# The first threshold of a top-204 search, from moments of the gate probabilities instead of statistics over the gate rows

## The chip, the cores and the metric

The kernel runs on one core of one Trainium2 chip. The metric is the time of one execution on the device in microseconds, the median of three runs. The engines are TensorE (PE), VectorE (DVE), ScalarE (ACT), GpSimd (POOL) and SyncE (SP), each with its own in-order queue; they are ordered among each other by semaphores.

## The reference, cut to what matters

Sixteen images of 192 channels and 32 x 32 pixels go through a clustering layer, an attention layer and a mixture of four experts. Only the gate of the attention matters for the change. For each image there are 1024 tokens:

```python
q, k, v, g = split(x @ W_qkvg + b_qkvg)
attn = softmax(q @ k.T * scale)          # 1024 x 1024
P  = softmax(g @ W_gp)                   # 1024 x 49
gw = P @ P.T                             # 1024 x 1024, the gate
mask = top-204 of each row of gw         # KEEP = int(1024 * 0.2)
attn = attn * mask;  attn /= attn.sum(-1) + 1e-8
out = attn @ v @ W_proj + b_proj
```

So each of the 1024 rows of `gw` needs its 204th largest value.

## The kernel before, in words

An image is held as 8 tiles of 128 tokens. Matrix products are done in float16 with the operands split in a high and a low part; P is scaled by `S_P` = 1024 and held in float32 in `pg`, padded to 128 columns (49 used from column 0 and again from column 64), and `PT_A`, `PT_B`, `PT_L` are float16 parts of its transpose.

After a stage on its own (the clustering layer for all images), the kernel handles image 0 alone, then makes 15 turns; turn i does the tokens, the gate, the search and the attention of image i together with the experts of image i-1. Last come the experts of image 15 alone. The order on each engine is written out by hand.

In `tokens_and_gates` of a turn, TensorE transposes P (L590, 8 transposes into banks 6 and 7), runs steps 3 and 4 of the experts' first product (`up_step`, five matmuls of 512 columns each, L486 to L490), waits for the float16 parts of the transpose (`pt_hi` from ScalarE, L888 and L889; `pt_lo` from VectorE, L1443 and L1444), and makes the 8 tiles of `gw` (four matmuls each, L603 and L604, into banks 0 to 3) with steps 5, 6 and 7 between them. ScalarE copies each tile of `gw` out of PSUM (L898) and does the Gelu of each expert step (L938) and its float16 part (L931); POOL makes the low part (L1044). Step 8 (`EARLY`) uses bank 0 again and first calls `gates_done`, a wait for all eight copies. From there `experts` runs: 8 units of 6 up steps and a `down_proj` of 4 tiles (L619 to L624, banks 6 and 7), each followed on VectorE by L1590.

The search for the 204th value goes on beside the experts. Its first guess is mean + 0.738 standard deviations of each row. VectorE takes the two from the first 512 elements of each row (`bn_stats`, L1450, one for each tile as ScalarE's copy of it arrives; `bn_aggr`, L1453), POOL takes the root (L1062), and VectorE writes threshold, bracket and step width (L1459 to L1465; L1465 releases ScalarE's counting). Then come four shared rounds: VectorE counts 4 tiles (L1490), ScalarE the other 4 (L914), and `search_update` moves every row whose count is more than 3.5 from 200, two times by a Newton step and two times by interpolation. A fifth count of all tiles follows, and the eight largest values below the threshold give the 204th exactly where the count is from 197 to 204 and no tie stands at the place. A tile with a row that isn't settled like this is done by `exact_tile` (L1561 to L1576), in rounds of 8 values (L1567, L1572): VectorE alone, after the experts and before the attention.

Three other places are used for prices below: L426 of the clustering stage, 32 float32 matmuls of 16 columns on 64 columns of weights; L519 to L523, the router, 40 float16 matmuls of 4 columns on 128 columns of weights; and L797, a ScalarE scaling of 49 columns out of PSUM into SBUF.

Of the kernel before, what the change touches and what calls it, by code (L numbers as in the profile page):

```python
# [6 lines left out]
F16 = mybir.dt.float16  # L7
# [7 lines left out]
TOK = SIDE * SIDE  # L15
# [81 lines left out]
def build(nc, x_in, consts, cW1, cb1, cW2, cb2, alpha, beta, Wqkvg, bqkvg, Wproj, bproj, Wgp,  # L97
# [6 lines left out]
    with ctx:  # L104
# [69 lines left out]
        mv2 = sb("mv2", [128, TILES, 2])  # L174
        rstd2 = sb("rstd2", [128, TILES])
        sg = sb("sg", [128, TILES, 2])
        gst = sb("gst", [128, TILES, 6])
        gmv = sb("gmv", [128, TILES, 2])
        gsd = sb("gsd", [128, TILES])

# [40 lines left out]
        def place(ap, at, n):  # L221
# [69 lines left out]
            wT_raw_done wT_raw_ready wprod_done wprod_hi wprod_ready w1_hi w1_lo w2_hi w2_lo small_split b2_moved  # L291
            x_loaded tok_done tok_copied ln1_var rstd1_ready xn_ready proj_added xt_done xt_hi xt_lo q_done q_hi q_lo
            vg_done vg_evac v_hi_done v_lo_done gl_ready p_exp p_ready pt_done pt_hi pt_lo gw_done gw_ready
            gate_stats gate_sd bad_ready bad_reduced
            thr_ready act_counted under_sign under_ready under_used f1_done h_act h_hi_done h_lo_done f2_done y_acc
            sc_done negm_ready e_ready w_masked wt_done wt_hi wt_lo av_done t2_ready
            ot_done out_copied out_stored ln2_var rstd2_ready xn2_ready x2t_done x2t_hi x2t_lo
# [58 lines left out]
        def _(pe):  # L356
# [183 lines left out]
            def tokens_and_gates(i, f):  # L540
# [47 lines left out]
                for b in range(2):  # L588
                    for k in range(4):
                        last = nc.tensor.transpose(PS[:, 6 + b, k * 128:(k + 1) * 128], pg[:, 4 * b + k, :], ident)  # L590
                    last.then_inc(s.pt_done, 1)
                if f is not None:
                    for k in range(SOON, EARLY - len(AMID)):
                        up_step(f, k)
                pe.wait_ge(s.pt_hi, 2 * (i + 1))
                pe.wait_ge(s.pt_lo, 2 * (i + 1))
                for n in range(TILES):
                    if n >= 2:
                        pe.wait_ge(s.gw_ready, TILES * i + n - 1)
                    for b in range(2):  # L600
                        o = PS[:, 2 * (n % 2) + b, :]
                        lhs = PT_A[:, n * 128:(n + 1) * 128]
                        mm(o, lhs, PT_B[:, 512 * b:512 * b + 512], start=True, stop=False)  # L603
                        last = mm(o, lhs, PT_L[:, 512 * b:512 * b + 512], start=False, stop=True)  # L604
                    last.then_inc(s.gw_done, 1)
                    if f is not None and n in AMID:
                        up_step(f, AMID[n])
# [93 lines left out]
            pe.wait_ge(s.small_split, 1)  # L701
            pe.wait_ge(s.b2_moved, 16)
            pe.wait_ge(s.gw_ready, TILES)
            scores(0, 0)
            scores(0, 1)
            attention(0, None, True)

            def turn(i, following):
                def gates_done():
                    pe.wait_ge(s.gw_ready, TILES * (i + 1))  # L710

                def first_scores():
                    pe.wait_ge(s.h_act, STEPS * i)
# [18 lines left out]
        def _(act):  # L732
# [122 lines left out]
            def tokens_and_gates(i, f):  # L855
# [29 lines left out]
                for b in range(2):  # L885
                    act.wait_ge(s.pt_done, 2 * i + b + 1)
                    m = slice(512 * b, 512 * b + 512)
                    nc.scalar.copy(PT_B[:, m], bank(6 + b))  # L888
                    nc.scalar.copy(PT_A[0:64, m], bank(6 + b)[0:64]).then_inc(s.pt_hi, 1)  # L889
                if f is not None:  # L890
                    for k in range(SOON, EARLY - len(AMID)):
                        expert_step(f, k)
# [206 lines left out]
        def _(dve):  # L1099
# [282 lines left out]
            def tokens_and_gates(i, f):  # L1382
# [62 lines left out]
                if f is not None:  # L1445
                    router_weights(f)

                for n in range(TILES):
                    dve.wait_ge(s.gw_ready, TILES * i + n + 1)
                    last = v.bn_stats(gst[:, n, :], gw[:, n, 0:512])  # L1450
                settled(last)
                for n in range(TILES):
                    last = v.bn_aggr(gmv[:, n, :], gst[:, n, :])  # L1453
                last.then_inc(s.gate_stats, 1)
                dve.wait_ge(s.gate_sd, i + 1)
                if f is not None:
# [6 lines left out]
                v.memset(low_end[:, 1, :], float(TOK))  # L1463
                settled(v.memset(high_end[:, 1, :], 0.0))
                v.tensor_scalar(nthr[:, :], thr[:, TILES - ACT_TILES:TILES], -1.0, None, ALU.mult).then_inc(s.thr_ready, 1)  # L1465

            def search_update(r):

# [226 lines left out]
```

## Time and profile before

| what | before |
|---|---|
| median of 3 runs | 3557.72 us |
| lowest and highest | 3556.62 and 3559.61 us |
| the profiled execution | 3557.53 us, of which the span 3555.4 us |
| mean granted TensorE clock | 0.911 of full speed |

The span runs from the first to the last instruction of the profiled execution; 2.1 us of its time lie around it. The clock is given as a share of 2.4 GHz. Idle time is shown in brackets behind an instruction, with what ended it.

### The profile page before, as it was taken

To read this page: it belongs to the slowest core of one execution; us is meant where nothing else is said; L and a number is where in the kernel's file an instruction comes from. 1 tells how busy PE (TensorE), PEld (TensorE's weight loads), DVE (VectorE), ACT (ScalarE), POOL (GpSimd) and SP (SyncE) were. 2 spreads that over 40 slices of the span, in tenths; PEclk is the share of its full clock that TensorE was granted. 3 is DMA by queue.
4 is the path that set the end of the run, shared out by engine and by line. 5 is a ranking of instruction groups with operands and counts; after the bars stand their busy time and mean duration, and the time that the engine had idled before them with its cause. 6 is when DMAs were issued, how large, how long until landed. Compare 5 with 4: busy or idle time off the path is not lost.

```text
span 3555.4 us, 65921 instructions
## 1 busy us (share of the span) xinstructions
PE 2927.1 (82%) x22736; PEld 2070.5 (58%) x22736; DVE 2473.0 (70%) x6101; ACT 2052.0 (58%) x3419; POOL 1349.2 (38%) x1098
## 2 busy tenths in 40 slices
PE   1544878969989897978879799897979899898989
PEld 1423555746656576655656666575756666565757
DVE  5567767767776777767677677767777677767761
ACT  5233745828566583836548384665738385665744
POOL 0011442704435271523516144452616244352614
PEclk9667989989999998989989899999989999999999
DMA  9100000000000000000000000000000000000000
GB/s 208 32 19 1 1 17 5 1 20 1 20 2 19 2 1 20 1 19 2 1 20 1 20 1 20 2 20 2 1 20 1 20 1 20 2 18 3 1 10 10
DMA packets 26228, 52.27 MB, mean 15 GB/s; under 512 B 11505, under 2 KB 15249, under 8 KB 25810
## 3 DMA queue, kind: packets, MB, share of 16 engines
q1 hardware_dynamic: 15056, 40.16, 4.2%
q10 hardware_dynamic: 10754, 7.00, 0.9%
q8 instruction: 205, 3.36, 0.4%
q14 instruction: 213, 1.74, 0.2%
HBM read 33.78 MB, written 13.37 MB: 13 GB/s over the span
## 4 chain that ended last, share of the span: by engine, by line
PE 68%; DVE 11%; issue 8%; ACT 7%; DVEq 4%; DMA 1%; ACTq 1%; POOL 0%; POOLq 0%; SPq 0%
PE PS L624 7%; PE PS L623 7%; PE PS L622 7%; PE PS L486 6%; PE PS L487 6%; PE PS L488 6%; PE PS L489 6%; PE PS L490 6%; PE PS L665 3%; DVEq L1104 3%; PE PS L677 2%; PE PS L679 2%; PE PS L678 2%; ACT gw L898 2%; DVE xn L1314 2%
## 5 line engine op out<-in xcount | busy, mean ns | idle before, releaser
L1044 POOL TENSOR_TENSOR h_lo<-h,h_hi 128x512 f16<-128x512 f32 x768 | 867.2, 1168 | 568.1 <-ACT h_hi L931 568.0
L622 PE MATMUL PS<-W2hl,h_hi 128*128 128x192 f16 x3072 | 755.7, 246 | 0.0
L623 PE MATMUL PS<-W2hl,h_hi 128*128 128x192 f16 x3072 | 755.7, 246 | 0.0
L624 PE MATMUL PS<-W2hl,h_lo 128*128 128x192 f16 x3072 | 755.7, 246 | 0.0
L938 ACT ACTIVATE h<-PS,b_col 128x512 f32<-128x512 f32 x768 | 531.6, 694 | 233.4 <-PE PS L490 147.2
L1590 DVE SCALAR_TENSOR_TENSOR t<-PS,mg,t 128x192 f32<-128x192 f32 x512 | 211.8, 416 | 454.5 <-PE PS L624 348.2
L1490 DVE TENSOR_SCALAR_CACHE_REDUCE scr<-gw,PS 128x1024 f16<-128x1024 f32 x384 | 490.3, 1277 | 7.5
L1039 POOL TENSOR_TENSOR rstd<-rstd,half_exp 128x4 f32<-128x4 f32 x64 | 66.4, 1038 | 1045.3 <-DVE rstd L1308 1045.3
L931 ACT CAST h_hi<-h 128x512 f16<-128x512 f32 x768 | 462.5, 622 | 0.0
L971 ACT ACTIVATE E<-PS,negm 128x1024 f32<-128x1024 f32 x128 | 142.7, 1115 | 364.7 <-DVE negm L1602 364.5
L486 PE MATMUL PS<-X,W1hi 128*128 128x512 f16 x768 | 291.8, 380 | 50.3 <-ACT h L938 28.0
L622 PEld LDWEIGHTS PS<-W2hl,h_hi 128*128 128x128 f16 x3072 | 300.6, 98 | 15.0
L914 ACT ACTIVATE scr<-gw,nthr 128x1024 f16<-128x1024 f32 x256 | 295.3, 1154 | 18.1 <-DVE nthr L1499 8.0
L624 PEld LDWEIGHTS PS<-W2hl,h_lo 128*128 128x128 f16 x3072 | 300.6, 98 | 0.0
L623 PEld LDWEIGHTS PS<-W2hl,h_hi 128*128 128x128 f16 x3072 | 300.6, 98 | 0.0
L487 PE MATMUL PS<-X,W1lo 128*128 128x512 f16 x768 | 291.3, 379 | 0.0
L488 PE MATMUL PS<-X,W1hi 128*128 128x512 f16 x768 | 291.3, 379 | 0.0
L489 PE MATMUL PS<-X,W1st 128*128 128x512 f16 x768 | 291.3, 379 | 0.0
L490 PE MATMUL PS<-X,W1st 128*128 128x512 f16 x768 | 291.3, 379 | 0.0
L677 PE MATMUL PS<-V,WT 128*128 128x192 f16 x1024 | 251.7, 246 | 40.6 <-issue 35.4
L679 PE MATMUL PS<-V,WT 128*128 128x192 f16 x1024 | 251.8, 246 | 0.0
L678 PE MATMUL PS<-V,WT 128*128 128x192 f16 x1024 | 251.7, 246 | 0.0
(354 smaller groups left out, 6388.4 us busy)
## 6 DMA issues: line engine op xcount, KB each, us to landing
x_main<-x SPq DMA_DIRECT2D x16, 512.0 KB, 4.4
out<-o_main SPq DMA_DIRECT2D x16, 512.0 KB, 3.4
gw<-x SPq DMA_DIRECT2D x8, 768.0 KB, 8.3
rem<-x SPq DMA_DIRECT2D x16, 256.0 KB, 4.4
out<-rem SPq DMA_DIRECT2D x16, 256.0 KB, 3.9
E<-x SPq DMA_DIRECT2D x4, 768.0 KB, 9.3
X<-x SPq DMA_DIRECT2D x4, 768.0 KB, 9.9
h_lo<-L_ffn_w ACTq DMA_DIRECT2D x2, 576.0 KB, 6.6
```

Of the source, the lines that this page charges most:

```text
L486: mm(o, lh, rh, start=True, stop=False)
L487: mm(o, ll, rh, start=False, stop=False)
L488: mm(o, lh, rl, start=False, stop=False)
L489: mm(o, lr, rr, start=False, stop=False)
L490: return mm(o, both_rests, rr2, start=False, stop=True)
L622: mm(o, h_hi[:, u % 2, j, tok], W2hl[:, e * HT + j, 0:CH], start=False, stop=False)
L623: mm(o, h_hi[:, u % 2, j, tok], W2hl[:, e * HT + j, CH:2 * CH], start=False, stop=False)
L624: last = mm(o, h_lo[:, u % 2, j, tok], W2hl[:, e * HT + j, 0:CH], start=False, stop=j == HT - 1)
L931: nc.scalar.copy(h_hi[:, u % 2, j, :], h32[:, k % 4, :]).then_inc(s.h_hi_done, 1)
L938: a(h32[:, k % 4, :], bank(up_bank(k)), ACT.Gelu, bias=b1_col[:, e * HT + j:e * HT + j + 1], scale=1.0 / (S_X * S_W)).then_inc(s.h_act, 1)
L1044: g.tensor_tensor(h_lo[:, u % 2, j, :], h32[:, k % 4, :], h_hi[:, u % 2, j, :], ALU.subtract).then_inc(s.h_lo_done, 1)
L1490: settled(v.tensor_scalar(junk[0], gw[:, n, :], thr[:, n:n + 1], None, ALU.is_ge, ALU.add, accum_out=cnt[:, n:n + 1]))
```

## The change

TensorE now forms two moments of P: M, a 49 x 49 matrix that sums p p' over the 1024 tokens (8 matmuls in float32 that accumulate over the tiles), and the sum of p (8 matmuls in float32 with a single column). ScalarE moves them to SBUF as float16 (`moments`, 64 x 50). TensorE multiplies the transposed P with them, one float16 matmul of 50 columns for each tile (`forms`, bank 6). VectorE gets the mean of a row from the last column and the second moment from a product with `pg` and a sum over 49 columns. `bn_stats` and `bn_aggr` are gone. The statistics now cover all 1024 elements of a row and don't need `gw`. There are new waits: ScalarE for `moments_done`, TensorE for `moments_ready` ahead of `forms` and for `gate_stats` in `gates_done` (bank 6), VectorE for `forms_done`, and VectorE for all eight copies of `gw` ahead of its first count.

```diff
@@ TensorE, tokens_and_gates
                     for k in range(4):
                         last = nc.tensor.transpose(PS[:, 6 + b, k * 128:(k + 1) * 128], pg[:, 4 * b + k, :], ident)
                     last.then_inc(s.pt_done, 1)
+                for n in range(TILES):
+                    mm(PS[0:64, 2, 0:GP], pg[:, n, 0:64], pg[:, n, 0:GP], start=n == 0, stop=n == TILES - 1)
+                for n in range(TILES):
+                    last = mm(PS[0:64, 2, GP:GP + 1], pg[:, n, 0:64], one_tile[:, 0:1], start=n == 0, stop=n == TILES - 1)
+                last.then_inc(s.moments_done, 1)
                 if f is not None:
                     for k in range(SOON, EARLY - len(AMID)):
                         up_step(f, k)
                 pe.wait_ge(s.pt_hi, 2 * (i + 1))
                 pe.wait_ge(s.pt_lo, 2 * (i + 1))
+                pe.wait_ge(s.moments_ready, i + 1)
+                for n in range(TILES):
+                    last = mm(PS[:, 6, n * 64:n * 64 + GP + 1], PT_B[0:64, n * 128:(n + 1) * 128], moments[:, :], start=True, stop=True)
+                last.then_inc(s.forms_done, 1)
...
                 def gates_done():
                     pe.wait_ge(s.gw_ready, TILES * (i + 1))
+                    pe.wait_ge(s.gate_stats, i + 1)
@@ ScalarE, tokens_and_gates, behind the copies of the transposed P and ahead of expert step 3
+                act.wait_ge(s.moments_done, i + 1)
+                nc.scalar.mul(moments[:, :], PS[0:64, 2, 0:GP + 1], S_P ** -2).then_inc(s.moments_ready, 1)
@@ VectorE, tokens_and_gates, behind router_weights
-                for n in range(TILES):
-                    dve.wait_ge(s.gw_ready, TILES * i + n + 1)
-                    last = v.bn_stats(gst[:, n, :], gw[:, n, 0:512])
-                settled(last)
-                for n in range(TILES):
-                    last = v.bn_aggr(gmv[:, n, :], gst[:, n, :])
+                dve.wait_ge(s.forms_done, i + 1)
+                forms = bank(6).rearrange("p (n c) -> p n c", n=TILES)
+                prod = scr[:, 0:TILES * GP].rearrange("p (n c) -> p n c", n=TILES)
+                settled(v.tensor_tensor(prod, forms[:, :, 0:GP], pg[:, :, 0:GP], ALU.mult))
+                settled(v.tensor_scalar(gmv[:, :, 0], forms[:, :, GP], S_P ** 2 / TOK, None, ALU.mult))
+                v.tensor_tensor(msq[:, :], gmv[:, :, 0], gmv[:, :, 0], ALU.mult)
+                settled(v.tensor_reduce(gmv[:, :, 1], prod, AX.X, ALU.add))
+                settled(v.scalar_tensor_tensor(gmv[:, :, 1], gmv[:, :, 1], S_P ** 2 / TOK, msq[:, :], ALU.mult, ALU.subtract))
+                last = v.tensor_scalar(gmv[:, :, 1], gmv[:, :, 1], 0.0, None, ALU.max)
                 last.then_inc(s.gate_stats, 1)
...
                 v.tensor_scalar(nthr[:, :], thr[:, TILES - ACT_TILES:TILES], -1.0, None, ALU.mult).then_inc(s.thr_ready, 1)
+                dve.wait_ge(s.gw_ready, TILES * (i + 1))
```

## Rows read from the trace of the kernel before

**Rows 1.** The page: busy time of each engine, share of the span, instructions

```profile
PE 2927.1 (82%) x22736; PEld 2070.5 (58%) x22736; DVE 2473.0 (70%) x6101; ACT 2052.0 (58%) x3419; POOL 1349.2 (38%) x1098
```

**Rows 2.** Two stages of image 6's turn: length, busy time by engine, clock

```profile
1433.00:1445.00 12.00, 10.44 (x47) 4.37 (x47) 10.74 (x30) 11.71 (x16) 5.60 (x5) 1.00 0.00 1
1445.00:1540.00 95.00, 94.98 (x796) 69.01 (x797) 68.54 (x172) 72.69 (x120) 65.04 (x52) 1.00 0.01 1
```

**Rows 3.** Timeline of that turn, VectorE: start, duration, operation, idle before

```profile
1440.62 5.08 DVE L1450 BATCH_NORM_STATS2 gst<-gw 128x6 f32<-128x512 f32 x8 [0.16 <-issue]
...
1450.58 0.16 DVE L1465 TENSOR_SCALAR nthr<-PS 128x4 f32<-128x4 f32 x1
1451.12 0.42 DVE L1590 SCALAR_TENSOR_TENSOR t<-PS,mg,t 128x192 f32<-128x192 f32 x1 [0.37 <-PE PS L624]
```

**Rows 4.** Timeline of that turn, TensorE

```profile
1428.41 1.04 PE L590 MATMUL PS<-cst,pg 128*128 128x128 f32 x8
1429.29 0.38 PE L486 MATMUL PS<-X,W1hi 128*128 128x512 f16 x1
...
1431.23 0.38 PE L490 MATMUL PS<-X,W1st 128*128 128x512 f16 x1
...
1433.09 0.38 PE L603 MATMUL PS<-WT 128*128 128x512 f16 x1 [1.48 <-DVE WT L1444]
...
1445.02 0.39 PE L486 MATMUL PS<-X,W1hi 128*128 128x512 f16 x1 [1.49 <-ACT gw L898]
```

**Rows 5.** Timeline of that turn, ScalarE

```profile
1431.62 0.69 ACT L938 ACTIVATE h<-PS,b_col 128x512 f32<-128x512 f32 x1
...
1434.15 1.93 ACT L898 COPY gw<-PS 128x1024 f32<-128x1024 f32 x2 [0.23 <-PE PS L604]
```

**Rows 6.** Waits of the whole span: who for whom, total us, times, longest

```profile
PE PS L603 <- DVE WT L1444: 24.8, 16, 2.6
...
ACT scr L914 <- DVE nthr L1465: 3.9, 1, 3.9
```

**Rows 7.** One line, L426: records, duration ns min/median/max, first and last start

```profile
L426 PE MATMUL PS<-gw,X x64: 231/267/268, 118.3 to 125.5; 96*64 96x16 f32 x64
```

**Rows 8.** Two stretches (L426; L519 to L523): length, TensorE busy (records), clock

```profile
122.30:125.70 3.40, 3.40 (x33) 0.50 0.00 0
1411.98:1413.10 1.12, 1.12 (x40) 0.50 0.00 0
```

**Rows 9.** One line, L797: an early ScalarE scaling out of PSUM, duration ns min/median/max

```profile
L797 ACT ACTIVATE g_bias<-PS x1: 243/243/243, 59.4 to 59.4; 128x49 f32<-128x49 f32 x1
```

**Rows 10.** Timeline of the turn of image 6, VectorE, a sum over 49 columns

```profile
1421.94 0.56 DVE L1428 TENSOR_REDUCE sg<-gl 128x8 f32<-128x392 f32 x1
```

**Rows 11.** Timeline of image 0, TensorE and ScalarE

```profile
222.63 1.94 PE L590 MATMUL PS<-cst,pg 128*128 128x128 f32 x8 [4.55 <-DVE Q L1414]
227.13 0.59 PE L603 MATMUL PS<-WT 128*128 128x512 f16 x1 [2.56 <-DVE WT L1444]
...
242.33 1.15 ACT L914 ACTIVATE scr<-gw,nthr 128x1024 f16<-128x1024 f32 x1 [3.90 <-DVE nthr L1465]
```

**Rows 12.** One line, L1465, in the turns of images 6 to 9: duration, start

```profile
L1465 DVE TENSOR_SCALAR nthr<-PS x1: 161/161/161, 1450.6 to 1450.6; 128x4 f32<-128x4 f32 x1
...
L1465 DVE TENSOR_SCALAR nthr<-PS x1: 163/163/163, 1669.0 to 1669.0; 128x4 f32<-128x4 f32 x1
...
L1465 DVE TENSOR_SCALAR nthr<-PS x1: 161/161/161, 1883.1 to 1883.1; 128x4 f32<-128x4 f32 x1
...
L1465 DVE TENSOR_SCALAR nthr<-PS x1: 161/161/161, 2085.1 to 2085.1; 128x4 f32<-128x4 f32 x1
```

**Rows 13.** Lines of the exact pass: count, duration, first and last start

```profile
L1567 DVE MAX8 top<-scr x7: 1227/1228/1228, 505.6 to 1768.9; 128x8 f32<-128x1024 f32 x7
L1575 DVE SCALAR_TENSOR_TENSOR gw<-gw,base,scr x4: 1283/1285/1285, 514.4 to 1773.6; 128x1024 f32<-128x1024 f32 x4
```

**Rows 14.** One line, L1461, in all images: duration ns min/median/max

```profile
L1461 DVE TENSOR_SCALAR stepw<-gsd x16: 166/1130/1132, 241.8 to 3288.9; 128x8 f32<-128x8 f32 x16
```

More of the change, by code:

```diff
@@ L176, in build @@
         sg = sb("sg", [128, TILES, 2])
-        gst = sb("gst", [128, TILES, 6])
+        moments = sb("moments", [64, GP + 1], F16)
+        msq = sb("msq", [128, TILES])
         gmv = sb("gmv", [128, TILES, 2])
@@ L293, in build @@
             vg_done vg_evac v_hi_done v_lo_done gl_ready p_exp p_ready pt_done pt_hi pt_lo gw_done gw_ready
-            gate_stats gate_sd bad_ready bad_reduced
+            moments_done moments_ready forms_done gate_stats gate_sd bad_ready bad_reduced
             thr_ready act_counted under_sign under_ready under_used f1_done h_act h_hi_done h_lo_done f2_done y_acc
@@ L703, in _ @@
             pe.wait_ge(s.gw_ready, TILES)
+            pe.wait_ge(s.gate_stats, 1)
             scores(0, 0)
```

## The prediction

> **What bounds the kernel now.** The page comes first: TensorE is busy for 82% of the span, VectorE for 70%, ScalarE for 58% [rows 1]. Those are means over stages, so the question is what waits for what around the gate. The stages of one turn, that of image 6, answer it. From 1445 to 1540 us TensorE has no gap: 94.98 of 95.00 us [rows 2]. In the 12 us before, where the gate rows are made, ScalarE is busy for 11.71 and TensorE for 10.44 [rows 2]: ScalarE sets the pace with the copies of the gate rows and the Gelus of steps 3 to 7, and TensorE's step 8 starts at 1445.02, when the last copy is done [rows 4].
>
> Then the timeline, to see where the statistics lie. VectorE begins them at 1440.62, takes 5.08 us for eight tiles without a wait between them, and releases ScalarE's counting with L1465 at 1450.58, 10.0 us later [rows 3]. The next thing it does, at 1451.12, waits for TensorE (0.37 us, L624), not for itself [rows 3]. The table of waits says the same of the other turns: ScalarE has waited for L1465 just once in the whole span, 3.9 us, and that is image 0 [rows 6, 11]. So in 15 of 16 images the statistics end in time; only in image 0, with no experts to cover them, do they stand on the path.
>
> On TensorE there is one hole beside the change: after the transposes and steps 3 and 4 it waits 1.48 us at 1433.09 for VectorE's low part of the transposed P [rows 4]. It comes once in every image (16 times, 24.8 us in all [rows 6]).
>
> **The change part by part.** *VectorE, removed and added.* Out go 5.08 us of row statistics and eight aggregates. In come two operations on 392 elements (0.56 us each, as L1428 [rows 10]) and four on eight elements (0.16 us, as L1465 [rows 3]), with some 0.3 us of drains, an estimate from the gaps between such rows: 0.56 x 2 + 0.16 x 4 + 0.3 = 2.1 us. They start where the old ones did, at 1440.62, because the router's weights come ahead of them; `gate_stats` then stands at 1442.7. In a turn I cost the gain at nothing: the work that hides the statistics is TensorE's run from 1445.02 to the first product at 1451.12, and VectorE only waits there longer. The new wait for all eight copies ahead of the first count costs nothing either, since that count stands behind L1590 at 1451.12 and the copies end by 1445.02; behind it in VectorE's queue stands only that L1590. Without that cover it would cost what is on show in image 0.
>
> *TensorE, added ahead of steps 3 and 4.* Sixteen float32 matmuls on 64 columns of weights. The nearest row is L426: 32 such matmuls leave 64 records, so two each [rows 7]. In its stretch 32 records start in 3.40 us, 0.106 us each, at a granted clock of 0.50 [rows 8]. Around 1433 the clock is 1.00 [rows 2], so I take half: 32 x 0.053 = 1.70 us. The upper bound is the row as it stands, 3.40 us; the lower one is a block that fits in TensorE's hole.
>
> By the Trainium skill, "FP8 and Floating Point Precision", TensorE Precision Notes, a true float32 matmul takes four passes. Priced by passes alone, 8 x 50 columns x 4 at 2.4 GHz are 0.67 us, and the block would vanish in the hole. The row disagrees: 16 columns in four passes would be 0.05 us at 1.2 GHz, and L426 shows 0.21 a matmul [rows 8]; the row decides.
>
> *TensorE, added ahead of the gate products.* Eight float16 matmuls. The router's forty take 1.12 us at clock 0.50 [rows 8], 0.028 each: 8 x 0.028 = 0.22 us, from 0.1 (halved) to 0.4 (doubled, for their 50 columns).
>
> *What this delays.* Steps 3 and 4 are ten matmuls; the first starts at 1429.29, the tenth at 1431.23 [rows 4], so 0.216 us apart, and the next could have followed at 1431.45. The gate products began at 1433.09 [rows 4]: the slack is 1.64 us. Now they begin 1.70 + 0.22 - 1.64 = 0.28 us later. `moments_ready` isn't late: ScalarE's copies of the transposed P end where step 3's Gelu began, at 1431.62 [rows 5], the block ends at 1429.29 + 1.70 = 1430.99, and the scaling of 49 columns takes 0.24 us [rows 9], so 1431.9; TensorE asks for it at 1433.15. ScalarE doesn't lose the 0.24: it must now wait for step 3 in any case, which ends 1.70 us later than before. Queued behind ScalarE's new wait are those Gelus and the copies. Its first copy had 0.23 us of idle time before it, waiting for TensorE [rows 5]; it has it again, and comes 0.28 later, as do all eight, step 8, and everything up to 1540. TensorE has no gap there that could give the time back [rows 2]. So a turn gets 0.28 us longer, and 15 turns 4.2 us. At the lower bound the block fits and 0.1 us is left: 1.5 us. At the upper, 3.40 + 0.22 - 1.64 = 1.98: 30 us.
>
> *The wait for `gate_stats` ahead of step 8.* It is there at 1442.7 and step 8 comes at 1445.3: 2.6 us to spare, nothing. POOL's root, released earlier, only moves forward in POOL's queue, ahead of the same low parts.
>
> *Image 0.* Here counting waited 3.90 us for L1465 [rows 11]. Now the threshold is ready before the last copy, and nothing is left of this wait, if the copies end when they did. The float32 block runs right behind the transposes, which end at 224.57; the gate products began at 227.13 [rows 11]. At this stage TensorE showed the slower duration (0.59 instead of 0.38 us for the same matmul [rows 4, 11]), so I take 3.40 us: 227.97, then 0.24 and 0.22, 228.4 against 227.13. That is 1.3 us late, of which a clock that rises earlier, with the hole filled, may give some back. So the gain is 2.6 to 3.9 us; I take the middle, 3.2.
>
> *Sum.* 15 x 0.28 - 3.2 = +1.0 us. On the profiled execution (3557.53 us, 2.1 of it around the span) that gives 3558.5; the median of the runs lies 0.2 above it, so **3558.7 us**. A measurement of this kernel can tell about 0.2% from no change, 7.1 us; this is no change.
>
> **The rivals.** *The exact pass gets more or less work.* The guess changes for every row, and the rows that stay unsettled with it. Four tiles in all went through the exact pass, with seven rounds [rows 13]. The turn of image 6 has one tile of two rounds and its period is 218.4 us; that of image 7, one round, 214.1; that of image 8 has none and 202.0 [rows 12]. So a tile costs 16.4 or 12.1 us, all of it on the path. Against a change: tied values at the 204th place can't be settled by any guess, the rows themselves are the same, and a row of one round can be no more than seven values short. For it: five counts with a tolerance of 3.5 needn't settle all of 16384 rows, and which rows fail hangs on the first guess. A mean over 1024 elements is a better guess than one over 512, so fewer is likelier than more. One fewer: 3558.7 - 16.4 = 3542; two fewer 3526. One more: 3575; two more 3591. (A row whose count stays above 204 would ask for 26 rounds, of which the two periods price each at 218.4 - 214.1 = 4.3 us; among the seven there is none.)
>
> *The float32 block costs more than its slack.* The place is TensorE between the transposes and step 3. From a block of 2.1 us on (a delay of 0.69, 15 x 0.69 - 3.2 = 7.1) the kernel is slower by more than 0.2%; at the upper bound it is 15 x 1.98 - 3.2 = +26.5, 3584 us. For it: the block accumulates into one place, 49 columns are more than L426's 16, and a wait may come in that the rows don't have. Against: L426's block accumulates too.
>
> *`gate_stats` holds up step 8.* A small VectorE operation can be stretched beside POOL's work: L1461 takes 0.17 us at its shortest, at 241.8 in image 0 where POOL has no low parts to make, and 1.13 at its median [rows 14]. From three operations stretched by 0.96 on, 1442.7 becomes later than 1445.3; all six would make it 1448.5, 3.2 late, 15 x 3.2 = 48 us, 3607. Against: in these 12 us POOL is busy for 5.60 only [rows 2]. The Trainium skill, "SBUF — State Buffer", SBUF: two separate sides, calls the port pair that the two engines share an exclusive lock, held for a whole instruction; the durations of L1461 agree with such a lock.
>
> *The statistics were on the path after all.* Then what lies between the last copy and L1465 could come back, 1450.58 - 1445.02 = 5.6 us a turn, 15 x 5.6 = 83 us, 3474. Against it stands that ScalarE waited for L1465 once [rows 6].
>
> **How the numbers follow.** No change in the exact pass and the delay as worked out: 0.32, 3558.7 us. Fewer exact tiles: 0.34, of which two or more 0.12. More: 0.20, of which two or more 0.07. The float32 block: 0.10. `gate_stats`: 0.03. The statistics on the path: 0.01. The first is within 0.2%; its own range, from the bounds of the block below 2.1 us and of image 0, is 3555 to 3565. Faster: 0.34 + 0.01 = 0.35. Same: 0.32. Slower: 0.20 + 0.10 + 0.03 = 0.33. The range from one tile fewer to one tile more with some delay, 3541 to 3578, leaves out two or more of either sign: 0.19.
>
> **What would show it.** In the changed profile TensorE's wait for L1444 ahead of the gate products should be gone in the turns, the 16 float32 matmuls take about 1.7 us, and step 8 still wait for the last copy, not for VectorE. VectorE's wait for L624 at the first L590 should grow from 0.37 to 2 us or more. The period of image 8's turn, with no exact pass, should be 202.3 us. The count of exact tiles decides the sign: any number other than four makes the prediction wrong in its main term, as does a period above 202.7 us (0.69 more).

## The result and the profile after

The changed kernel takes **3519.82 us** (median of 4 runs, 3517.77 to 3522.58) against 3558.21 us (4 runs, 3556.62 to 3559.61): 0.9893 of the time, 95% interval 0.9876 to 0.991, 38.4 us less. The forecast was 3558.7 us with a range that began at 3541; the time lies below it.

The page, which answers to [rows 1]: VectorE is busy for 99 us less, TensorE for 40 us more.

```profile
PE 2966.7 (84%) x23376; PEld 2104.4 (60%) x23376; DVE 2374.5 (67%) x5893; ACT 2055.3 (58%) x3435; POOL 1350.0 (38%) x1098
```

The two stages of image 6's turn, the first from just ahead of the gate products to step 8, the second the 95 us behind it (columns as in [rows 2]). Neither changes its character: ScalarE fills the first, TensorE the second.

```profile
1413.20:1425.20 12.00, 10.55 (x54) 4.41 (x49) 8.43 (x25) 11.91 (x17) 6.36 (x6) 1.00 0.00 0
1425.20:1520.20 95.00, 94.96 (x796) 68.99 (x797) 65.59 (x163) 72.67 (x120) 64.37 (x52) 1.00 0.01 2
```

TensorE's timeline in that turn, beside [rows 4]. The float32 block stands from 1408.77 to 1410.73 and pushes steps 3 and 4 back; the hole of 1.48 us ahead of the gate products is gone; step 8 still waits 1.49 us for the last gate copy.

```profile
1407.80 1.04 PE L591 MATMUL PS<-cst,pg 128*128 128x128 f32 x8
1408.77 1.13 PE L594 MATMUL PS<-pg 128*64 128x49 f32 x16
1409.74 1.06 PE L596 MATMUL PS<-one_tile,pg 128*64 128x1 f32 x16
1410.73 0.39 PE L487 MATMUL PS<-X,W1hi 128*128 128x512 f16 x1
...
1412.99 0.37 PE L605 MATMUL PS<-moments,WT 64*128 64x50 f16 x8
1413.29 0.39 PE L613 MATMUL PS<-WT 128*128 128x512 f16 x1
...
1425.24 0.39 PE L487 MATMUL PS<-X,W1hi 128*128 128x512 f16 x1 [1.49 <-ACT gw L912]
```

One TensorE stretch, the block, in that turn and in image 0: length, TensorE busy, then PEld busy (its weight loads), the others, and the clock. The loads fill the stretch.

```profile
1408.77:1410.73 1.96, 1.96 (x34) 1.95 (x33) 0.54 (x1) 1.96 (x5) 1.37 (x2) 1.00 0.00 0
224.70:228.27 3.57, 3.57 (x33) 3.49 (x32) 1.97 (x4) 1.28 (x3) 0.00 (x0) 0.50 0.00 0
```

VectorE's timeline there, beside [rows 3]. The new statistics take 2.0 us, from L1465 to L1470 (2.1 in the forecast); `nthr` (L1482) is there 4.35 us ahead of the first down product instead of 0.37.

```profile
1420.74 0.57 DVE L1465 TENSOR_TENSOR scr<-PS,pg 128x392 f32<-128x392 f32 x1
...
1422.59 0.17 DVE L1470 TENSOR_SCALAR gmv<-gmv 128x8 f32<-128x8 f32 x1
...
1426.82 0.16 DVE L1482 TENSOR_SCALAR nthr<-PS 128x4 f32<-128x4 f32 x1
1431.33 0.42 DVE L1608 SCALAR_TENSOR_TENSOR t<-PS,mg,t 128x192 f32<-128x192 f32 x1 [4.35 <-PE PS L634]
```

Image 0, TensorE and ScalarE, beside [rows 11]. Counting starts at 239.77 without a wait; it was 242.33.

```profile
222.83 1.94 PE L591 MATMUL PS<-cst,pg 128*128 128x128 f32 x8 [4.55 <-DVE Q L1428]
...
228.31 0.21 ACT L903 ACTIVATE moments<-PS 64x50 f16<-64x50 f32 x1 [2.33 <-PE PS L596]
...
228.66 0.49 PE L605 MATMUL PS<-moments,WT 64*128 64x50 f16 x8 [0.39 <-ACT moments L903]
229.08 0.61 PE L613 MATMUL PS<-WT 128*128 128x512 f16 x1
...
239.77 1.15 ACT L928 ACTIVATE scr<-gw,nthr 128x1024 f16<-128x1024 f32 x1
```

The exact pass, whose rows of before are [rows 13]: three rounds instead of seven (L1585) and two tiles instead of four (L1593).

```profile
L1585 DVE MAX8 top<-scr x3: 1227/1228/1228, 708.1 to 1732.0; 128x8 f32<-128x1024 f32 x3
L1593 DVE SCALAR_TENSOR_TENSOR gw<-gw,base,scr x2: 1283/1284/1284, 716.8 to 1736.7; 128x1024 f32<-128x1024 f32 x2
```

Last, VectorE where it goes past the exact pass of image 10's turn, in which neither kernel has a tile: L1549 and L1567 are the last operation ahead of the test of `any_bad`, and the next line is the first product behind it. "issue" means that nothing in the profile released it. First before, then after.

```profile
2376.48 0.15 DVE L1549 TENSOR_REDUCE bad_int<-bad_int 1x1 int32<-1x8 int32 x1
2381.52 0.74 DVE L1590 SCALAR_TENSOR_TENSOR t<-PS,mg,t 128x192 f32<-128x192 f32 x2 [4.89 <-issue]
```

```profile
2339.62 0.15 DVE L1567 TENSOR_REDUCE bad_int<-bad_int 1x1 int32<-1x8 int32 x1
2343.45 0.74 DVE L1608 SCALAR_TENSOR_TENSOR t<-PS,mg,t 128x192 f32<-128x192 f32 x2 [3.68 <-issue]
```

**Where the 34.6 us between the two profiled spans (3555.4 and 3520.8) went.** Turns are compared from one image's first query copy on ScalarE to the next image's.

| part | before | after | difference, us |
|---|---|---|---|
| start to image 1's turn (image 0's counting) | | | -3.3 |
| the four turns with a tile before (images 1, 2, 6, 7) | 868.7 | 835.8 | -32.9 |
| the ten clean turns, without a tile in either (images 3 to 5 and 8 to 14) | 2012.14 | 2010.46 | -1.7 |
| image 15's turn and the end | 300.6 | 303.8 | +3.2 |

So the exact pass is nearly all of it: the tiles of images 1 and 6 are gone, 17.4 and 17.2 us. Image 2's turn is unchanged and image 7's 1.6 us longer. A clean turn is about as long as before (201.41 for 201.62 us, the mean without image 14), but two changes cancel in it: the gate stage (first Gelu to first gate copy) is 8.40 instead of 7.57 us in every turn, 0.83 longer, and VectorE's way past the exact pass 1.2 us shorter. The experiments take these three apart. The last row goes against the gain: 1.1 of its 3.2 us lie ahead of image 15's first gate copy and 1.6 in its attention (from the first masked tile to the last sum 48.0 us before, 49.6 after). The row comes to 302.8 us with the block alone (run 9) and to 301.2 and 300.6 with the block off the path (runs 11 and 12); what lengthens the attention there was not traced.

### The profile page after: what moved, and what is told of

It reads as the page before. It is cut to its first block, busy times and chain, and to the rows that moved or that the text cites. A ratio compares the mean times of both kernels' runs of the same rounds, so it can differ in the third digit from the quotient of the medians.

```text
span 3520.8 us, 66974 instructions
## 1 busy us (share of the span) xinstructions
PE 2966.7 (84%) x23376; PEld 2104.4 (60%) x23376; DVE 2374.5 (67%) x5893; ACT 2055.3 (58%) x3435; POOL 1350.0 (38%) x1098
## 4 chain that ended last, share of the span: by engine, by line
PE 71%; DVE 10%; issue 7%; ACT 6%; DVEq 3%; DMA 1%; ACTq 1%; POOL 0%; POOLq 0%; SPq 0%
PE PS L634 7%; PE PS L632 7%; PE PS L633 7%; PE PS L487 7%; PE PS L488 6%; PE PS L489 6%; PE PS L490 6%; PE PS L491 6%; PE PS L675 3%; DVEq L1118 3%; PE PS L687 2%; PE PS L689 2%; PE PS L688 2%; ACT gw L912 2%; DVE xn L1328 2%
## 5 line engine op out<-in xcount | busy, mean ns | idle before, releaser
L632 PEld LDWEIGHTS PS<-W2hl,h_hi 128*128 128x128 f16 x3072 | 300.6, 98 | 15.0
L634 PEld LDWEIGHTS PS<-W2hl,h_lo 128*128 128x128 f16 x3072 | 300.6, 98 | 0.0
L633 PEld LDWEIGHTS PS<-W2hl,h_hi 128*128 128x128 f16 x3072 | 300.6, 98 | 0.0
L687 PE MATMUL PS<-V,WT 128*128 128x192 f16 x1024 | 252.1, 246 | 38.7 <-issue 34.6
L675 PE MATMUL PS<-cst,E 128*128 128x128 f32 x1024 | 148.0, 293 | 127.7 <-DVE E L1625 127.7
L689 PE MATMUL PS<-V,WT 128*128 128x192 f16 x1024 | 252.2, 246 | 0.0
```

The lines of the kernel that those rows point to most:

```text
L632: mm(o, h_hi[:, u % 2, j, tok], W2hl[:, e * HT + j, 0:CH], start=False, stop=False)
L633: mm(o, h_hi[:, u % 2, j, tok], W2hl[:, e * HT + j, CH:2 * CH], start=False, stop=False)
L634: last = mm(o, h_lo[:, u % 2, j, tok], W2hl[:, e * HT + j, 0:CH], start=False, stop=j == HT - 1)
```

## The experiments

Every run with an interval is compared with the kernel before on its own chip. A tile is one row block of an image that goes through the exact pass.

**1 and 2. Both kernels without the exact pass** (the pass is left out, and unsettled rows stay as the search leaves them).

```
-                any_bad = dve.value_load(bad_int[0:1, TILES:TILES + 1], min_val=0, max_val=most)
-                with dve.If(any_bad > 0):
...
-                            exact_tile(n, rounds)
```

> The kernel after without the exact pass: the loads of the round counts, the branch over the pass and the pass itself are left out, so a row that the search did not settle keeps what the search gave it. Theory A (the gain is two exact tiles fewer and a shorter way past the pass; the statistics themselves cost 0.8 us a turn on TensorE and save 2.5 us in image 0): this kernel is SLOWER than the kernel before without the pass by 15 x 0.83 - 2.5 = 10 us; about 3436 us. Theory B (the freed VectorE is what made the kernel faster): it is faster than that kernel by 30 us or more.

> The kernel before without the exact pass, left out in the same way. Theory A: 62 us of four exact tiles and some 4.5 us a turn of loads and branch go: about 3425 us, and faster than the kernel after without the pass by about 10 us. Theory B: slower than that kernel by 30 us or more.

Measured: after without it 3459.66 us (0.9722, 0.9706 to 0.9738), before without it 3488.22 us (0.9803, 0.9787 to 0.982). The pair misses: with the exact pass gone from both, the changed kernel is not slower but 28.6 us faster. The trace of the second says why it is no clean comparison. Its gate stage is disturbed in 14 of 15 turns (some 9.67 us from first Gelu to first copy in nine, 9.50 and 9.56 in two, 8.83 in three, where before has 7.57). VectorE there, image 6's turn, with POOL's low part of the expert steps (L1044) between: a copy of the low part of P that takes 0.29 us elsewhere takes 1.18, after 0.44 us of nothing further up.

```profile
1391.66 0.29 DVE L1444 COPY WT<-WT 64x512 f16<-64x512 f16 x1 [0.44 <-issue]
1391.98 0.69 DVE L1443 TENSOR_TENSOR WT<-PS,WT 128x512 f16<-128x512 f32 x1
...
1392.63 2.31 POOL L1044 TENSOR_TENSOR h_lo<-h,h_hi 128x512 f16<-128x512 f32 x2 [1.86 <-ACT h_hi L931]
1392.75 1.18 DVE L1444 COPY WT<-WT 64x512 f16<-64x512 f16 x1
```

The same two in the kernel before:

```profile
1432.65 0.29 DVE L1444 COPY WT<-WT 64x512 f16<-64x512 f16 x1
1432.90 2.27 POOL L1044 TENSOR_TENSOR h_lo<-h,h_hi 128x512 f16<-128x512 f32 x2 [1.86 <-ACT h_hi L931]
```

The order of the two is what differs. In the 14 turns the copy starts 0.12 to 0.13 us behind POOL's operation and takes 1.17 or 1.18 us; in all 15 turns of the kernel before it starts 0.25 us ahead of it and takes 0.29. The 0.44 us made it late (0.07 in the kernel before); nothing in the profile ends them.

TensorE's hole ahead of the gate products grows from 1.48 to 2.74 us in each of the 14. In eleven of them its granted clock then falls to the lower level for the first products, as here in image 6's turn. Stretches of that kernel, steps 3 and 4, the hole, the products behind it:

```profile
1388.20:1391.40 3.20, 3.13 (x19) 1.68 (x17) 0.69 (x1) 3.06 (x7) 2.28 (x2) 1.00 0.01 3
1391.40:1394.08 2.68, 0.00 (x1) 0.04 (x2) 2.28 (x4) 2.24 (x5) 1.45 (x2) 0.88 0.01 3
1394.08:1397.16 3.08, 3.08 (x8) 1.08 (x9) 2.63 (x15) 1.01 (x1) 0.86 (x1) 0.55 0.00 0
```

In the other three (images 3, 8 and 10) the clock stays at the higher level behind the same hole. The first gate product of image 3:

```profile
790.21 0.38 PE L603 MATMUL PS<-WT 128*128 128x512 f16 x1 [2.74 <-DVE WT L1444]
```

So 1.26 of the 2.1 us are the longer wait and 0.84 the lower clock, and the hole alone doesn't decide the clock. The gate stage is undisturbed in every turn of the kernel before, so this loss is no part of the result. Over the 14 turns it comes to 26.6 us in the stage and 7.3 in the eight copies behind it; without it run 2 would take some 3454 us, an estimate, 5 below run 1, which is the sign that the first theory had. Whether the block is what keeps it out of run 1 is asked by run 10.

**3 and 4. The guess from half of the columns, in the kernel after, and from all, in the kernel before.**

```
-                for n in range(TILES):
-                    mm(PS[0:64, 2, 0:GP], pg[:, n, 0:64], pg[:, n, 0:GP], start=n == 0, stop=n == TILES - 1)
+                for n in range(TILES // 2):
+                    mm(PS[0:64, 2, 0:GP], pg[:, n, 0:64], pg[:, n, 0:GP], start=n == 0, stop=n == TILES // 2 - 1)
...
-                    last = v.bn_stats(gst[:, n, :], gw[:, n, 0:512])
+                    for b in range(2):
+                        last = v.bn_stats(gst[:, n, 6 * b:6 * b + 6], gw[:, n, 512 * b:512 * b + 512])
```

> The kernel after with the moments over the first 512 tokens alone, as the statistics of the kernel before: half the float32 matmuls, the same method. If the sample decides which rows stay unsettled: the same four exact tiles as before (images 1, 2, 6, 7), seven rounds, about 3548 us. If the method does (float16 moments): two tiles or another number, in other images.

> The kernel before with statistics over all 1024 elements of a row (two of the old operations for a tile, 5.4 us more of VectorE in each image). If the sample decides: two exact tiles in images 2 and 7, three rounds, as in the kernel after. The time tells how well 5.4 us of VectorE are covered: all on the path would be 86 us more than the 34 us of two tiles fewer give back, so 3610; wholly covered but for image 0, 3530.

Measured: 3548.01 us (0.9962, 0.9951 to 0.9973) with half the sample in the kernel after. Its four tiles lie in images 1, 2, 6 and 7, as before: with the old sample the old images are back, whatever computes the moments (with six rounds instead of seven). With half the block the gate stage is 7.83 us, 0.26 over before.

The other run missed: 3605.2 us (1.0132, 1.0115 to 1.0149), and not two tiles but four, one in image 2, two in image 7, one in image 13. Two kernels with the same full sample, summed in different ways, leave different tiles. Images 1 and 6 have no tile in either of them, and one each in both kernels with the first half, so for these two images the result goes with the sample. But the larger sample as such doesn't leave fewer tiles: here two others came in, one more in image 7 and one in image 13. The run shows VectorE's cover besides: 5.1 us more statistics a turn make the first down product's sum start 4.2 us later behind the last gate copy (10.3 instead of 6.15), and nothing is waited for there any more:

```profile
1452.60 0.16 DVE L1466 TENSOR_SCALAR nthr<-PS 128x4 f32<-128x4 f32 x1
1452.73 0.42 DVE L1591 SCALAR_TENSOR_TENSOR t<-PS,mg,t 128x192 f32<-128x192 f32 x1
```

**5 to 7. Other guesses at the same cost**: the kernel after with 0.700 and with 0.780 standard deviations above the mean, and the kernel before with the other half of the columns.

```
-SEARCH_Z, SEARCH_DENS = 0.738, 0.24
+SEARCH_Z, SEARCH_DENS = 0.700, 0.24
...
-                    last = v.bn_stats(gst[:, n, :], gw[:, n, 0:512])
+                    last = v.bn_stats(gst[:, n, :], gw[:, n, 512:1024])
```

> The kernel after with the first guess at mean + 0.700 standard deviations instead of 0.738; every instruction is the same, and only the threshold search's starting point moves. Theory A: which tiles are left to the exact pass hangs on where the search starts, with no direction: images 2 and 7 (in every run so far) stay, other images come or go; 3520 us with the same two tiles and some 17 us for each further image with a tile. Theory B: a guess farther from the right one leaves systematically more: ten tiles or more, 3650 us.

> The same with 0.780 standard deviations, the other side. Theory A: as for 0.700: images 2 and 7 and perhaps another one, 3520 to 3555 us. Theory B: ten tiles or more, 3650 us.

> The kernel before with the statistics over the other 512 columns of each gate row: the same instructions, another sample. Theory A: the exact pass is a draw from the guess: images 2 and 7 stay, images 1 and 6, which had a tile with the first half in both kernels, may go, others may come: 3524 us (two tiles) to 3575 us (five). Theory B: half a row as the sample leaves images 1 and 6 whichever half it is (the full row alone is better): four tiles or more, 3555 to 3575 us.

| guess | tiles (rounds) | images | us |
|---|---|---|---|
| before: first half, 0.738 | 4 (7) | 1, 2, 6, 7 | 3558.2 |
| after: all columns by forms, 0.738 | 2 (3) | 2, 7 | 3519.8 |
| 3: first half by forms | 4 (6) | 1, 2, 6, 7 | 3548.0 |
| 4: all columns by VectorE | 4 (7) | 2, 7, 7, 13 | 3605.2 |
| 5: 0.700 | 6 (10) | 1, 2, 5, 5, 7, 13 | 3579.1 |
| 6: 0.780 | 4 (7) | 2, 6, 7, 7 | 3552.2 |
| 7: second half | 6 (11) | 1, 2, 5, 7, 7, 8 | 3585.6 |

The last three are one run each. The line that ends a tile (L1593, L1575), in runs 5 and 7; its count is that of the tiles:

```profile
L1593 DVE SCALAR_TENSOR_TENSOR gw<-gw,base,scr x6: 1284/1285/1286, 507.1 to 3002.2; 128x1024 f32<-128x1024 f32 x6
```

```profile
L1575 DVE SCALAR_TENSOR_TENSOR gw<-gw,base,scr x6: 1283/1284/1286, 511.3 to 2001.9; 128x1024 f32<-128x1024 f32 x6
```

Images 2 and 7 have a tile under every guess; all the rest comes and goes. In three kernels with the same instructions the time follows the count: two tiles 3519.8, four 3552.2, six 3579.1 us, some 15 us each. The guess of the kernel after has the fewest of seven. The second theory, of a systematic loss away from the right guess (ten tiles or more), falls, and so does the one that half a row always leaves images 1 and 6. A milder loss on either side of 0.738 isn't excluded by one run each of 0.700 and 0.780; run 4 shows that 0.738 on the full sample can leave four tiles as well. The first theory had priced 0.700 too low (3520 and 17 for each further image, but image 5 has two tiles), and set five tiles as its upper end for the other half, which has six.

**8. The way past the exact pass**: eight memsets of an unused tile in the kernel before, where VectorE waits anyway.

```
                     for k in range(4):
+                        if u == 1 and k == 0:
+                            for m in range(8):
+                                v.memset(pad[:, m % 8:m % 8 + 1], 0.0)
```

> The kernel before, with 8 memsets of one column of an unused tile on VectorE in each turn, put where VectorE waits for TensorE's down products anyway, ahead of the part with the exact pass. In the kernel before VectorE is idle for 4.89 us on its way past the exact pass where that has nothing to do; in the kernel after, and in the two kernels with other instructions ahead of it, 3.7 us or so. Theory A: this depends only on where VectorE's instructions lie, so 8 more instructions ahead of it shorten it too: about 1.2 us less in each of 15 turns, 18 us, 3540 to 3545 us, with the same four exact tiles and every other part of a turn unchanged. Theory B: it follows from what the change does in the turn (its other times, other semaphores): the way stays 4.9 us, and the time 3558 to 3560 us.

Measured: 3553.3 us (0.9987, 0.9978 to 0.9997), with the four tiles of before. VectorE in image 10's turn:

```profile
2371.25 0.15 DVE L1550 TENSOR_REDUCE bad_int<-bad_int 1x1 int32<-1x8 int32 x1
2375.04 0.74 DVE L1594 SCALAR_TENSOR_TENSOR t<-PS,mg,t 128x192 f32<-128x192 f32 x2 [3.64 <-issue]
```

The way is 3.64 us instead of 4.89: the mechanism is that of the first theory, since nothing but eight instructions elsewhere was added. The kernel before has the short way itself in its last turn, whose instructions stand a second time behind the loop:

```profile
3379.87 0.15 DVE L1549 TENSOR_REDUCE bad_int<-bad_int 1x1 int32<-1x8 int32 x1
3383.56 0.74 DVE L1590 SCALAR_TENSOR_TENSOR t<-PS,mg,t 128x192 f32<-128x192 f32 x2 [3.54 <-issue]
```

The size is not: of 1.2 us a clean turn keeps 0.8 (200.80 instead of 201.62), the profiled span 8.5 us and the median of the runs 4.1, where 18 were expected. The rest is given back at other places of a turn: from the first query copy to the products that write P 10.4 us instead of 9.8, the mean of the 14 turns of the loop, and from the first to the last matmul of the weighted values 39.6 to 40.3 instead of 39.6. What moves them was not traced further.

**9 and 10. The block alone**: the change's work on TensorE and ScalarE put into the kernel before, with nobody reading the forms, the statistics kept; with the exact pass, and without.

```
+                for n in range(TILES):
+                    mm(PS[0:64, 2, 0:GP], pg[:, n, 0:64], pg[:, n, 0:GP], start=n == 0, stop=n == TILES - 1)
...
+                act.wait_ge(s.moments_done, i + 1)
+                nc.scalar.mul(moments[:, :], PS[0:64, 2, 0:GP + 1], S_P ** -2).then_inc(s.moments_ready, 1)
...
+                for n in range(TILES):
+                    last = mm(PS[:, 6, n * 64:n * 64 + GP + 1], PT_B[0:64, n * 128:(n + 1) * 128], moments[:, :], start=True, stop=True)
```

> The kernel before with the change's work on TensorE and ScalarE put in, at the same places, and nothing taken from it: the 16 float32 products of the moments, ScalarE's scaled copy, TensorE's wait for it and the 8 forms, which nobody reads. The statistics of the gate rows stay, so every first guess, and with it the exact pass, is that of the kernel before (four tiles, seven rounds). Theory A: the block's price is what the gate stage shows after the change, 0.83 us in each of 15 turns and about 2 us in image 0: 3558 + 14 = 3572 us (3569 to 3576). Theory B, the prediction's own price of 0.28 us a turn: 3564 us. Theory C: code placement gives 1.2 us a turn back here too, although VectorE's own instructions are unchanged: 3554 us; not expected.

> The kernel of the run before this one (before, with the block on TensorE that nobody reads), and without the exact pass, which is left out. Without the exact pass the kernel before took 3488 us and the kernel after 3460 us, although the kernel after has the longer gate stage; in the former TensorE's granted clock falls to 0.5 in most gate stages. Theory A: TensorE's idle stretch before the gate products lets the clock fall there, and the block, which fills it, keeps it at 1.00: about 3460 us plus the 3 to 5 us that the later start of image 0's counting costs, 3460 to 3467 us, with the clock at 1.00 in every gate stage. Theory B: the clock falls for another reason (the statistics, the place of the turns against something periodic): the block's 0.8 us a turn come on top of 3488 us, 3497 to 3502 us.

Measured: 3571.46 us (1.0035, 1.0021 to 1.0049) and 3464.66 us (0.9737, 0.9721 to 0.9753), both in the first theory's range. With the tiles of before, the change's work makes the kernel **14.1 us slower**: the gate stage is 8.40 us in all 15 turns. VectorE's code is that of before, and so is its way past the exact pass (image 10's turn):

```profile
2384.69 0.15 DVE L1561 TENSOR_REDUCE bad_int<-bad_int 1x1 int32<-1x8 int32 x1
2389.53 0.74 DVE L1602 SCALAR_TENSOR_TENSOR t<-PS,mg,t 128x192 f32<-128x192 f32 x2 [4.69 <-issue]
```

Without the exact pass the block makes the kernel 23.6 us *faster* than run 2: TensorE has no hole left, and its clock stays at the higher level through the gate stage of every turn. VectorE's 0.44 us are there as in run 2, but steps 3 and 4 come later and POOL's operation with them: the copy starts 0.88 us ahead of it and takes 0.29. So the block takes away the hole and the stretched copy at once, and which of the two keeps the clock up is not told apart. The same stretch of the turn in that kernel, from the block to the gate products:

```profile
1381.00:1384.00 3.00, 3.00 (x32) 2.35 (x31) 0.21 (x1) 2.74 (x6) 1.77 (x2) 1.00 0.03 5
1384.00:1387.00 3.00, 3.00 (x27) 1.72 (x25) 2.11 (x5) 2.20 (x6) 0.55 (x1) 1.00 0.02 5
1387.00:1390.00 3.00, 3.00 (x21) 1.45 (x21) 2.78 (x9) 2.94 (x5) 2.36 (x2) 1.00 0.00 0
```

Runs 1 and 10 are the clean pair that runs 1 and 2 weren't: both have the block and no exact pass, and they differ by the statistics and their waits alone. Run 1, with the new ones, is 5.0 us faster by the medians (on two chips, whose kernels before lie 1.6 us apart). In the traces it is 6.1 us ahead where image 1's turn begins (363.7 against 369.8), and a turn takes 199.7 against 199.6 us. So the freed VectorE is worth what image 0 gains and nothing in a turn.

**11 and 12. The block off the path.** First the moments in 8 products (a column of ones beside P gives the sums), made behind steps 3 and 4 in the hole, and the forms behind the first gate product. Then also the forms behind all gate products, where TensorE waits for the last copy, with its wait for the statistics moved from step 8 to the first down product.

```
-                    mm(PS[0:64, 2, 0:GP], pg[:, n, 0:64], pg[:, n, 0:GP], start=n == 0, stop=n == TILES - 1)
...
                 if f is not None:
                     for k in range(SOON, EARLY - len(AMID)):
                         up_step(f, k)
+                for n in range(TILES):
+                    last = mm(PS[0:64, 2, 0:64], pg[:, n, 0:64], pg[:, n, 64:128], start=n == 0, stop=n == TILES - 1)
+                last.then_inc(s.moments_done, 1)
```

> The kernel after with the moments in 8 float32 products instead of 16 (a column of ones stored beside P gives the sums), made behind the early expert steps 3 and 4, where TensorE waits for ScalarE's copies, and the forms made behind the first gate product. The guesses come out of the same sums. Theory A: the 0.83 us that the change added to each gate stage were the block and the forms ahead of the products; with both off that path the stage from the first Gelu to the first gate copy goes back from 8.40 to 7.6 to 7.9 us, 8 to 12 us over 15 turns, and image 0 gains about 1 us: 3508 to 3513 us if the exact pass keeps its two tiles. Theory B: the clock or ScalarE's copies set the stage, and it stays at 8.3 us or more: 3520 us. If the rounding of the forms shifts a guess, the exact pass can come out with another tile, which costs some 17 us more or less and is read from the trace.

> The kernel of the last run (moments in 8 products behind steps 3 and 4), with the forms made behind all gate products, where TensorE waits 1.49 us for ScalarE's last gate copy, with the moments in a bank that the second gate product needs only half-way, and with TensorE's wait for the statistics moved from step 8 to the first down product. In the last kernel the stage from the first Gelu to the first gate copy was back at 7.57 us but the gate copies took 11.30 instead of 10.82 us. Theory A: those 0.48 us were the forms (0.34 us) and the wait for the scaled moments ahead of them; both gone, the gate copies take 10.82 us again, no part of a turn is longer than in the kernel before, and the time is 5 to 8 us below the last kernel's: 3507 to 3513 us with the two exact tiles of images 2 and 7. Theory B: VectorE's chain from the forms to the threshold now ends too late, and the first sum of the first down product starts later than the 6.15 us behind the last gate copy: about 1 us a turn, 3515 to 3525 us.

Measured: 3516.99 us (0.9886, 0.987 to 0.9903) and **3507.42 us** (0.9862, 0.9845 to 0.9878), both with the tiles of the kernel after. The first falls short of its 3508 to 3513: the gate stage is back at 7.57 us, but the eight copies take 11.30 instead of 10.82, since the forms stand in their way. TensorE in image 6's turn, with the block in the hole (0.40 of 1.48 us left) and the forms ahead of the second product:

```profile
1405.84 1.15 PE L597 MATMUL PS<-pg 128*64 128x64 f32 x16
1407.39 0.38 PE L612 MATMUL PS<-WT 128*128 128x512 f16 x1 [0.40 <-DVE WT L1459]
...
1408.39 0.40 PE L605 MATMUL PS<-moments,WT 64*128 64x64 f16 x8
```

The second has both at their old length, 7.57 and 10.81 us. VectorE then reads the forms late, and still has time left ahead of the first down product:

```profile
1420.81 0.57 DVE L1467 TENSOR_TENSOR scr<-PS,pg 128x392 f32<-128x392 f32 x1 [3.45 <-PE PS L615]
...
1428.01 0.42 DVE L1610 SCALAR_TENSOR_TENSOR t<-PS,mg,t 128x192 f32<-128x192 f32 x1 [0.85 <-PE PS L633]
```

That is the fastest kernel of the study, 12.4 us below the kernel after by their medians, which is what 15 turns of 0.83 us come to.

## Why the prediction was wrong

*What failed: the term "no change in the exact pass".* The forecast let the four tiles stand (0.32) and kept its range to one tile more or fewer. Two fewer was there as a rival, with 3526 us and a chance of 0.12, left out of the range. The measured tiles cost 17.4 and 17.2 us a turn for the 16.4 it had, and the time came out 6 us below that rival's. Its own chances had fewer tiles (0.34) ahead of no change (0.32), and the forecast still went by the latter. Both arguments for the chances were off. "Tied values can't be settled by any guess" can hold for images 2 and 7 alone, which had a tile in every run with the exact pass (that ties are the reason isn't shown); the others come and go. And "a mean over 1024 elements is a better guess" doesn't give two fewer: run 4 has the same sample, spares images 1 and 6 as well, and still has four tiles. Of the seven guesses one leaves two, four leave four and two leave six, so that no others came in for the two that went is luck, as far as these draws tell. A draw with that spread asks for a range of two tiles either way, by the prediction's own prices 3526 to 3591, and even that ends 6 us above the time.

*The float32 block was mis-sized.* 1.70 us was forecast, 1.96 measured, 0.061 us a record. The weight loads fill it (PEld busy for 1.95 of 1.96 us); that they set its pace is argued, since no run changed their columns. L426's row was the right one, but halving it for the clock was too good: the block itself takes 3.57 us at the lower level and 1.96 at the higher. Steps 3 and 4 took 2.17 with a gap of 0.09 behind them, the forms 0.30 instead of 0.22. So 1.96 + 0.30 + 2.17 + 0.09 stand from the end of the transposes to the first product, and the transposes 0.09 longer: 4.61 us where 3.80 stood, 0.81 us late, and 0.83 by the gate stage, not 0.28. Run 9 priced it alone at 14.1 us, above the 7.1 from which the forecast called the kernel slower. With the tiles and VectorE's code of before, as in that run, its slower rival is right in the delay (0.83 for 0.69 us), though not in the block of 2.1 us that it named. The Trainium skill, "TensorE: Matmul & The Clock Gate", LDWEIGHTS (loading the stationary operand), has a load's time go by the columns of the weights, columns / 1.2 in ns; by it 32 loads of 64 columns are 1.71 us, an estimate, and the trace shows 1.96. No moving columns stand in that formula, and the trace agrees with it so far: L594 with 49 moving columns and L596 with one take 0.97 and 0.99 us for their sixteen records.

*Image 0* came out at the low end of its range: counting starts 2.6 us earlier (242.33 to 239.77) where 2.6 to 3.9 was given and 3.2 taken; the block at the lower clock took 3.57 us for 3.40. Image 1's turn begins 3.3 us earlier.

*What held.* The wait ahead of the gate products is gone; step 8 waits for the last copy and not for VectorE; `gate_stats` stands at 1422.8, 2.5 us ahead of it (2.6 forecast); VectorE's spare time grew from 0.37 to 4.35 us, so its saving is worth nothing in a turn, as runs 1 and 10 show. Image 8's turn, 202.3 us in the forecast, is 201.4 (202.0 before), as the starts of L1482 in images 6, 8 and 9 show beside [rows 12]; a near figure by luck, as said below:

```profile
L1482 DVE TENSOR_SCALAR nthr<-PS x1: 162/162/162, 1426.8 to 1426.8; 128x4 f32<-128x4 f32 x1
...
L1482 DVE TENSOR_SCALAR nthr<-PS x1: 161/161/161, 1843.1 to 1843.1; 128x4 f32<-128x4 f32 x1
L1482 DVE TENSOR_SCALAR nthr<-PS x1: 161/161/161, 2044.5 to 2044.5; 128x4 f32<-128x4 f32 x1
```

*What no step foresaw*: the shorter way past the exact pass, which hides the 0.83 us in the period. By the period alone the delay of the gate stage would not have been seen.

## What to carry to other kernels

Where data decide how much work a later stage gets, a change of a guess is a draw: make some draws at the same cost (another sample, a shifted constant) before its work is put down to the change, and price the change's own instructions by a kernel that runs them unread. A small float32 matmul cost about the same here with 1, 49 or 64 moving columns; so make fewer of them, put them into a stretch where their engine waits, and read what they write as late as the reader allows. Here eight products instead of sixteen and that order were together worth 12 us.

## What the runs showed of the hardware

- VectorE takes 4.7 to 5.0 or 3.6 to 3.9 us to load `any_bad` and go past the exact pass in a turn of the loop, by where the code lies: with eight memsets elsewhere 3.64, with the block but VectorE's code of before 4.69, and 3.54 in the last turn of the kernel before, behind the loop (turns of images 10 and 15). By the Trainium skill, "Runtime: NRT & Kernel Launch", Instruction fetch mechanics, a taken branch out of the pages at hand waits for its target to be fetched; the numbers agree with that, but no run here shows the fetch itself.
- A VectorE copy (64x512, float16) that started 0.25 us ahead of POOL's low part took 0.29 us, and one that started 0.12 us behind it 1.18, in every turn looked at (15 of the kernel before, 14 of run 2).
- With this copy stretched, TensorE waited 2.74 instead of 1.48 us, and its granted clock then fell to the lower of its two levels in eleven of 14 turns (0.55 over the next 3.08 us in image 6's) and stayed at the higher one in three. The gate stage was 2.1 us longer where it fell and 1.26 where it didn't; with the block that nobody reads that kernel was 23.6 us faster. What decides the clock in these turns, and what the 0.44 us ahead of VectorE's first copy are, was not tried.
- Sixteen float32 products with 64 columns of weights kept the weight loads busy for 1.95 us, eight for 1.01, whether they streamed 1, 49 or 64 columns; at the lower clock sixteen took 3.49.
